# Four chained attention layers beside a recurrent scan: one tile's cross-attention moved out of the scan, two bursts of exponentials made one, the first queries stacked on TensorE

## The chip, the cores and the metric

The kernel runs on the 8 cores of one Trainium2 chip, in one launch. The metric is the device time of the slowest core, in microseconds. Each core has TensorE (PE; PEld is its weight load), VectorE (DVE), ScalarE (ACT), GpSimd (POOL) and SyncE (SP, which here only issues transfers). Each engine works through its own list in order; semaphores join them.

## What is computed

Four layers follow each other on `x` (4 batches, 512 tokens, 128 features). Two cores share one batch: both compute all 512 tokens of L0 and L1, and from L2 on each owns every second token (256 of them, two tiles of 128).

```python
# L0: cross-attention (8 heads of 16) to 154 context rows, then a state space recurrence
x = residual + mha(layernorm(x), layernorm(ctx))
U = (layernorm(x) @ W_in.T + b_in) @ Bmat
s_t = silu(s_{t-1} @ A.T) + U_t                # 512 steps, 64 states, strictly serial
x = x + states @ Cmat + mod
# L1: cross-attention (16 heads of 8) to the context, then layernorm
# L2S: causal self-attention (16 heads of 8); L2X: cross-attention to the context; then an MLP with gelu
# L3: causal cross-attention (16 heads of 64) to the context
...
```

Every softmax subtracts the true maximum of its row, so each attention has two passes over its scores: first maxima, then scores, exponentials and products with the values.

## The kernel before, in words

**Order of work.** `make_plan` writes one list of steps (`add`), and each engine walks through that list and issues its share of each step, so the order in which steps are added is the order on every engine, SP and POOL among them. Tokens come in four blocks of 128 (`NB`) and, from L2 on, two own tiles (`NT`). A `None` in a list of items is a pause, a slot in which nothing of that list is added. `warm` is a matmul of 512 columns without use for the result, which keeps TensorE busy.

**Prelude.** Context and first block are normed, L0's keys and the first block's queries are projected, and the first block goes through L0, so that the recurrence can begin. Keys and queries are cut into three bf16 parts (`split3`), written to DRAM and loaded back in another layout (`split`: one write and one or more loads on SP's queue). After split number 1 (the first queries) SP issues the large loads of later parameters. The first block's attention comes from `run`, with `mixed` putting two `warm` into each pause; norms, turn and queries of the other three blocks and L0's values stand ahead of or behind it.

**Scan.** The 511 steps of the recurrence each are one tiny matmul (`scan`, L882) and one Silu on ScalarE (L1267), each waiting for the other. After every `scan` step the loop adds one item of other work: from `main` (the blocks' L0 rest, L1, and the preparation of L2S), or from `aside_work` (keys of L3, and tile 0's L2S and L2X, the list `tile`). After step 384 `aside_work` has precedence. Since exponentials need another function table than Silu, they are done in bursts (`burst`): the recurrence pauses, all scores of a batch go through, each followed by a `warm`, and the recurrence goes on. There are five: L0's blocks 1 to 3, L1's blocks 0 and 1, tile 0's L2S, and `JOINED`, in which L1's block 2 and tile 0's L2X wait for each other (`JOIN`) and go together. Probabilities stay in `PR` (8 slots, `FULLS`) until the products take them.

**Tail.** After the scan the last block runs through L1, tile 1 through L2S (`halves`) and L2X, then MLP and L3: the list `main`. Its queries are brought into their layout not through DRAM but by TensorE (`stack`, 24 matmuls with the 0/1 matrix `PLACE`). The list `beside` (MLP and L3 of tile 0, 35 items) is laid into it by the table `TAIL`: behind item k of `main` come so many items of `beside` and so many `warm`. `PLACE` lies in the space of L0's queries, so it is loaded in the scan's middle (`places`, step 256).

The planner also keeps `aside(layer, b)`: the tile whose attention uses its own PSUM bank and buffers during the scan.

Of the kernel before, what the change touches and what calls it, by code (L numbers as in the profile page):

```python
# [26 lines left out]
BF16 = mybir.dt.bfloat16  # L27
# [30 lines left out]
FULLS, LEFTS = 8, 3  # L58
# [84 lines left out]
class Step:  # L143
# [18 lines left out]


def make_plan():
# [11 lines left out]
    full_used, left_used = [0] * FULLS, [0] * LEFTS  # L176
    scanning = [False]
    order, turned_for = {}, {}

# [11 lines left out]
    def aside(layer, b):  # L191

        return layer in (L2S, L2X) and b == 0
# [37 lines left out]
    def split(layer, what, first, n):  # L231

        slot = count["sp"] % SLOTS
        add("split", layer, what, first, n, loads[slot], sp=1)
        loads[slot] += 3 if what == "k" and not layer.own_keys and layer.per_tile == 2 else layer.per_tile
        for b in range(first, first + n) if what == "q" or layer.own_keys else [0]:
            needs[what, layer.name, b] = (slot, loads[slot])
# [112 lines left out]
    def attend(layer, b, unit):  # L350
# [6 lines left out]
        def step(part):  # L357
# [6 lines left out]
            i = o_bank(layer, b, p)  # L364
            add("attend", layer, b, unit, part, at, left, opens, i, o_last[i], values, last, a=int(last))
# [4 lines left out]
            if closes:  # L370
                add("attended" if layer.wide else "attended_out", layer, b, p, i, count["a"], aside(layer, b), o=1)
                o_last[i] = count["o"]
        return [] if layer.wide and kind == "left" else [lambda part=part: step(part) for part in range(n_parts)]

    def attended(layer, b, by="dve"):
# [3 lines left out]
        return [None, weighed, None, later("attendedT", layer, b, by, aside(layer, b), g1=1), None]  # L379
# [45 lines left out]

    def table(function):
# [8 lines left out]
    def warm_between():  # L435
# [8 lines left out]
    attention = run([(L0, 0)])  # L444
    at = len(L0.max_banks(0)) + 1
    emit(mixed(attention[:at] + [later("prebias", "L0bo", "x", 0, NB, xd=1), later("probs")] + attention[at:] +
               [back(L0, 0, 1), None] + state_input(0, 1) + [project(L0, "q", "x", 1, rest, "dve")]))


# [1247 lines left out]
```

## Time and profile before

| | |
|---|---|
| time, median of 3 runs | 501.83 us (501.4 to 501.94) |
| profiled execution: its own time | 502.05 us |
| its span on the slowest core (core 4) | 499.9 us |
| spans of the 8 cores | 496.6 to 499.9 us |
| PE busy / PEld / DVE / ACT / POOL | 452.6 / 253.3 / 193.1 / 156.5 / 28.2 us |
| first scan matmul, last Silu on core 4 | 45.26 us, 362.86 us |

The time is that of the slowest core, with about 2 us around its span. A busy TensorE says little here: warming matmuls fill it. What counts is the chain: prelude (0 to 45), scan (45 to 363), tail (363 to the end), one after the other. In rows of the timeline the first number is the start, the second the duration of the group, and the bracket is the time for which that engine sat idle before it, with what ended it.

### The profile page before, as it was taken

How to read it: one execution, taken by the hardware profiler on the slowest of the kernel's cores; microseconds unless marked ns; L12 is line 12 of the kernel's file. 1: busy time of each engine (PE TensorE's matmuls, PEld its weight loads, DVE VectorE, ACT ScalarE, POOL GpSimd, SP SyncE). 2: the span in 40 equal slices, each digit the busy share in tenths (PEclk: the TensorE clock that was granted, in tenths of full speed). 3: DMA queues.
4: the chain of work that ended last, by engine and by line, in shares of the span. 5: the costliest groups of instructions: out<-in, count | busy, mean ns of one | idle time of the engine just before them, and what ended most of it. 6: DMA issues, size and time to landing. Idle time of an engine off the chain costs nothing.

```text
span 499.9 us, 9581 instructions; the slowest of 8 cores (496.6 to 499.9 us)
## 1 busy us (share of the span) xinstructions
PE 452.6 (91%) x3780; PEld 253.3 (51%) x3780; DVE 193.1 (39%) x575; ACT 156.5 (31%) x629; POOL 28.2 (6%) x60
## 2 busy tenths in 40 slices
PE   0388999999999999999999999999978889889996
PEld 0143455554445554445545554456545534447885
DVE  2545244432241620242513144512464783443632
ACT  1012325422335233335222623372333015123220
POOL 2207300000000000000000000000000000000000
PEclk9998999999999999999999999999999999979999
DMA  4493300300100020100020002000000100000000
GB/s 116 88 247 127 96 1 1 71 12 0 33 1 1 17 63 1 34 1 1 16 49 1 2 17 49 0 2 1 17 17 2 31 1 1 1 2 1 0 7 7
DMA packets 24388, 14.23 MB, mean 28 GB/s; under 512 B 20786, under 2 KB 23346, under 8 KB 24082
## 3 DMA queue, kind: packets, MB, share of 16 engines
q1 hardware_dynamic: 24056, 12.89, 10.0%
q10 hardware_dynamic: 288, 0.73, 0.5%
q8 instruction: 31, 0.51, 0.4%
q14 instruction: 13, 0.11, 0.1%
HBM read 10.19 MB, written 3.42 MB: 27 GB/s over the span
## 4 chain that ended last, share of the span: by engine, by line
PE 81%; DVE 8%; issue 5%; ACT 4%; DMA 1%; POOL 1%; DVEq 0%; POOLq 0%; ACTq 0%
PE bank L882 78%; DVE negmax L1476 2%; ACT L1267 1%; DMA context<-in_context 1%; ACT probs L1246 1%; POOL rstd L866 1%; PE bank L1117 1%; PE bank L914 1%; DVE stats L1335 1%; PE bank L1132 1%; DVE normed L1349 0%; PE bank L1201 0%; ACT L1246 0%; DVE parts L1295 0%; DVE normedT L1387 0%
## 5 line engine op out<-in xcount | busy, mean ns | idle before, releaser
L882 PE MATMUL bank<-warm_columns,warm_weights 128*128 128x128 bf16 (+2 forms) x1012 | 245.6, 311 | 3.0 <-ACT probs L1246 2.2
L882 PEld LDWEIGHTS bank<-states_and_inputs,params 128*65 128x65 f32 x1022 | 100.3, 135 | 127.0 <-ACT states_and_inputs L1267 117.1
L1267 ACT ACTIVATE states_and_inputs<-bank 64x1 f32<-64x1 f32 x511 | 83.9, 164 | 199.8 <-PE bank L882 199.8
L882 PE MATMUL bank<-states_and_inputs,params 128*65 128x1 f32 x1022 | 140.5, 206 | 0.9 <-ACT states_and_inputs L1267 0.6
L882 PEld LDWEIGHTS bank<-warm_columns,warm_weights 128*128 128x128 bf16 x1012 | 90.1, 113 | 14.8 <-issue 5.5
L1476 DVE TENSOR_REDUCE negmax<-bank 128x2 f32<-128x320 f32 (+4 forms) x100 | 53.4, 549 | 67.8 <-PE bank L882 67.5
L1246 ACT ACTIVATE probs<-bank 128x512 f32<-128x512 f32 x64 | 37.1, 596 | 30.5 <-PE bank L882 29.8
L866 POOL TENSOR_TENSOR rstd<-rstd 128x1 f32<-128x1 f32 (+2 forms) x19 | 11.3, 592 | 415.9 <-DVE rstd L1340 415.9
L882 PE MATMUL bank<-L_queries,L_keys 102*128 102x128 bf16 (+4 forms) x224 | 23.8, 250 | 2.0 <-DVE L_queries L1431 1.6
L882 PE MATMUL bank<-L_keys,L_queries 96*128 96x160 bf16 (+2 forms) x96 | 24.4, 330 | 1.0 <-DVE negmax L1476 0.7
L882 PEld LDWEIGHTS bank<-L_queries,L_keys 102*128 102x128 bf16 (+4 forms) x224 | 17.8, 127 | 9.4 <-issue 2.7
L1492 DVE COPY attended<-bank 128x512 f32<-128x512 f32 (+1 forms) x10 | 5.9, 585 | 39.6 <-PE bank L882 39.6
L882 PE MATMUL bank<-consts 128*128 128x512 bf16 (+3 forms) x56 | 18.3, 326 | 0.0
L1431 DVE CAST L_queries<-bank 3x512 bf16<-3x512 f32 (+1 forms) x14 | 9.8, 697 | 16.2 <-PE bank L882 16.2
L1509 DVE RECIPROCAL reciprocals<-bank 128x16 f32<-128x16 f32 (+2 forms) x20 | 4.4, 218 | 26.7 <-PE bank L1117 13.4
L1542 DVE TENSOR_TENSOR residual<-bank,residual 128x128 f32<-128x128 f32 (+1 forms) x10 | 3.2, 318 | 29.1 <-PE bank L882 29.1
L882 PEld LDWEIGHTS bank<-L_keys,L_queries 96*128 96x128 bf16 (+1 forms) x96 | 10.9, 130 | 5.8 <-DVE negmax L1476 2.6
L1492 DVE COPY L_attended<-bank 128x512 f32<-128x512 f32 x2 | 1.4, 692 | 27.1 <-PE bank L882 27.1
L882 PE MATMUL bank<-L2S_keys,L2S_queries 96*128 96x512 bf16 x24 | 9.1, 384 | 2.3 <-issue 1.2
L882 PE MATMUL bank<-consts,negmax_parts 128*6 128x128 bf16 (+2 forms) x98 | 10.1, 232 | 0.7 <-issue 0.7
L914 PE MATMUL bank<-params,normed 128*128 128x128 f32 x12 | 3.3, 340 | 8.2 <-DVE normed L1349 8.2
L1307 DVE TENSOR_SCALAR L_keys<-bank,params 64x160 f32<-64x160 f32 x16 | 6.1, 383 | 10.3 <-PE bank L882 10.2
(170 smaller groups left out, 422.1 us busy)
## 6 DMA issues: line engine op xcount, KB each, us to landing
params<-in_params SPq DMA_DIRECT2D x1, 2125.0 KB, 16.9
parts_dram<-parts SPq DMA_DIRECT2D x10, 192.0 KB, 2.2
params<-in_params SPq DMA_DIRECT2D x1, 1670.0 KB, 11.4
L2S_keys<-parts_dram SPq DMA_DIRECT2D x8, 96.0 KB
parts_dram<-parts SPq DMA_DIRECT2D x3, 240.0 KB, 2.5
consts<-in_consts SPq DMA_DIRECT2D x1, 672.0 KB, 17.8
parts_dram<-parts SPq DMA_DIRECT2D x1, 576.0 KB, 3.2
L_queries<-parts_dram SPq DMA_DIRECT2D x1, 576.0 KB
```

The costliest lines, as they stand in the source:

```text
L866: nc.gpsimd.tensor_tensor(RS[0:p, 1, at:at + n], RS[0:p, 0, at:at + n], RS[0:p, 2, at:at + n], ALU.pow).then_inc(rstd_ready, 1)
L882: return nc.tensor.matmul(out, lhsT, rhs, start=start, stop=stop, skip_group_check=True)
L914: ins = nc.tensor.transpose(G0[:, b * C:(b + 1) * C], rows, ident())
L1117: ins = nc.tensor.transpose(G0[:, p * 128:(p + 1) * 128], OS[side][:, p * C:(p + 1) * C], ident())
L1132: nc.tensor.transpose(G1[:, 0:C], CTK[:, side, :], ident()).then_inc(g1_full, 1)
L1246: nc.scalar.activation(out, SBK[st.u % 2][:, 0:w], ACT.Exp).then_inc(p_ready, 1)
L1267: nc.scalar.activation(ZU[0:S, t:t + 1], SCAN[0:S, t:t + 1], ACT.Silu).then_inc(silu_ready, 1)
L1307: return nc.vector.tensor_scalar(out, in_, scale, bias, ALU.mult, ALU.add)
L1335: ins = nc.vector.bn_stats(ST[0:p, at + b, :], src[0:p, first + b, :])
L1431: nc.vector.tensor_copy(*negmax_rows(st)).then_inc(g0_free if st.args[-1] else g1_free, 1)
L1476: nc.vector.tensor_reduce(NMX[:, slot, h0:h0 + n_h], MB[i][:, 0:n_h * n].rearrange("p (h n) -> p h n", h=n_h), AXX, ALU.max, negate=True). ...
L1492: nc.vector.tensor_copy(OS[side][:, 0:n], OB[i][:, 0:n]).then_inc(o_free, 1)
```

## The change

- **Bursts.** `aside` now holds L2S of tile 0 alone. Its scores no longer have a burst of their own; they wait (`JOIN`) for L1's block 2 and share its burst (`JOINED`). The burst then has 12 full units, so four slots of probabilities are lent by `Q3`, a buffer of the tail (`LENT`, `probs_full`).
- **Tail.** Tile 0's L2X keeps its projection and maxima in the scan; its scores, exponentials, products and output projection go to the tail (`streamed`, 16 items) ahead of the MLP in `beside`. `TAIL` is a new table: 51 items of `beside` instead of 35, and 76 `warm` instead of 92.
- **Prelude.** The first queries are stacked by TensorE. The list is `main`, with values, norm, turn and queries of the other blocks laid in by a table `PRELUDE` (8 items, 27 `warm`). `PLACE` has its own space and is loaded at the start. The large parameter loads come behind split number 0 (the keys). L0's loads back from DRAM are two of half the rows each, with an order of rows that fits the stacked one. POOL's second group of fills comes one norm earlier.
- **Pauses.** Seven more ahead of L0's remaining blocks, two more ahead of own queries, ten ahead of tile 0's L2S maxima, five ahead of its L2X maxima; an empty item that held a slot is now a plain pause.
- `hold` and `release` are checks of the planner and issue nothing.

```diff
-FULLS, LEFTS = 8, 3
+FULLS, LEFTS, LENT = 8, 3, 4
 TAIL = {
-    4: (0, 3), 5: (0, 2), 6: (1, 0), 8: (1, 0), 12: (0, 1), 14: (0, 1), 15: (2, 1), 17: (1, 0), 19: (1, 0),
-    23: (1, 1), 25: (0, 1), 27: (0, 1), 28: (1, 0), 33: (2, 0), 34: (1, 1), 36: (0, 1), 39: (0, 2), 40: (0, 2),
...
+    1: (2, 0), 2: (0, 1), 4: (1, 0), 5: (2, 0), 7: (6, 0), 8: (2, 0), 10: (1, 1), 11: (1, 0), 13: (0, 2), 14: (2, 0),
+    15: (0, 1), 16: (1, 0), 17: (1, 0), 18: (0, 1), 19: (2, 0), 22: (1, 0), 24: (1, 2), 25: (0, 1), 26: (2, 0),
...
+PRELUDE = {
+    0: (0, 1), 4: (0, 2), 6: (0, 1), 7: (0, 1), 13: (1, 1), 14: (1, 0), 15: (2, 3), 18: (0, 1), 19: (0, 1),
+    21: (0, 1), 23: (0, 5), 28: (1, 0), 37: (1, 1), 38: (0, 2), 39: (0, 2), 41: (0, 2), 43: (0, 1), 45: (0, 1),
+    47: (1, 1), 49: (1, 0)}
...
-    full_used, left_used = [0] * FULLS, [0] * LEFTS
+    full_used, left_used = [0] * FULLS + [None] * LENT, [0] * LEFTS
...
-        return layer in (L2S, L2X) and b == 0
+        return layer is L2S and b == 0
...
-        pause = [None] * 2 if layer.own_keys else [nothing] if (layer, b) in ((L1, NB - 2), (L2X, 0)) else [None]
+        pause = [None] * 2 if layer.own_keys else [None]
...
+    def merge(main, beside, table):
+        for k, item in enumerate(main):
+            n_beside, n_warm = table.get(k, (0, 0))
+            emit([item] + beside[:n_beside] + [warm] * n_warm)
+            beside = beside[n_beside:]
...
-    emit(norm("c", 0, CB) + norm("x", 0, 1) + [later("ctx_turn", g0=1), later("biases"), later("operand", L0)] +
-         key_prep(L0) + [turn(L0, "x", 0, 1), project(L0, "q", "x", 0, 1, "act")] + norm("x", 1, rest) +
-         [turn(L0, "x", 1, rest)] + value_prep(L0) + [warm] * 4)
...
+    main = norm("c", 0, CB) + norm("x", 0, 1) + [later("ctx_turn", g0=1), later("biases"), later("operand", L0)] + key_prep(L0) + \
+        [turn(L0, "x", 0, 1), project(L0, "q", "x", 0, 1, "stack")] + stack(L0, 0) + [None] + run([(L0, 0)]) + [back(L0, 0, 1), None]
+    main += state_input(0, 1)
+    beside = [item for item in value_prep(L0) + norm("x", 1, rest) + [turn(L0, "x", 1, rest), later("prebias", "L0bo", "x", 0, NB, xd=1),
+              later("probs"), project(L0, "q", "x", 1, rest, "dve")] if item]
+    merge(main, beside, PRELUDE)
...
-        own = [None, None] + own_queries(b // PER_BATCH, by) if b % PER_BATCH == PER_BATCH - 1 else []
+        own = [None] * (4 if by == "dve" else 2) + own_queries(b // PER_BATCH, by) if b % PER_BATCH == PER_BATCH - 1 else []
...
-    first = PAUSE + [None] * 8 + [x for b in range(1, NB) for x in slow_maxima(L0, b)] + \
+    first = PAUSE + [None] * 15 + [x for b in range(1, NB) for x in slow_maxima(L0, b)] + \
...
-    tile = PAUSE + slow_maxima(L2S, 0) + [burst((L2S, 0))] + products(L2S, 0) + front(L2X, 0, 1, "dve") + \
-        [later("prebias", "L2Xbo", "o", 0, 1, xd=1)] + PAUSE + slow_maxima(L2X, 0) + [JOIN] + products(L2X, 0)
-    JOINED = burst((L1, NB - 2), (L2X, 0))
+    tile = PAUSE + [None] * 10 + slow_maxima(L2S, 0) + [JOIN] + products(L2S, 0) + front(L2X, 0, 1, "dve") + \
+        [later("prebias", "L2Xbo", "o", 0, 1, xd=1)] + PAUSE + [None] * 5 + slow_maxima(L2X, 0)
+    JOINED = burst((L1, NB - 2), (L2S, 0))
...
-        if t == 2 * C:
-            add("places")
...
+    def streamed(layer, b):
+        out, waiting = [], []
+        for unit in layer.units(b):
+            out += [score(layer, b, unit)] + (waiting.pop(0) if len(waiting) == HELD else [])
+            waiting.append(attend(layer, b, unit))
+        return out + sum(waiting, []) + attended(layer, b) + [back(layer, b, 1)]
...
-    beside = [item for item in mlp(0) + wide(0) if item]
...
+    beside = [item for item in streamed(L2X, 0) + mlp(0) + wide(0) if item]
+    merge(main, beside, TAIL)
...
-        PLACE = QS[L0].rearrange("p g n -> p (g n)")[:, 0:3 * 8 * STACK].rearrange("p (i n) -> p i n", i=3 * 8)
+        PLACE = sb("places", [128, 3 * 8, STACK], BF16)
...
+            return PR[:, i, :] if i < FULLS else Q3[:, 4 * (i - FULLS) // 2:4 * (i - FULLS) // 2 + 2, :].rearrange("p t n -> p (t n)")
...
+            sp.dma_start(PLACE[:, :, :], places_dram.rearrange("p (i n) -> p i n", i=3 * 8)).then_inc(places_in, 16)
...
-                    for a in range(layer.per_tile):
-                        half = dram.rearrange("i (a d g) n -> a i d g n", a=layer.per_tile, d=layer.hd)[a]
+                    for a in range(2):
+                        half = dram.rearrange("i (a d g) n -> a i d g n", a=2, d=8)[a]
...
-                    if st.sp == 1:
+                    if st.sp == 0:
...
-                    if st.ln in (2, 3):
+                    if st.ln in (1, 3):
...
+                    parameters(f"{layer.name}wv")
...
+                    dve.wait_ge(bias_ready, 1)
...
-    nc = bacc.Bacc("TRN2", target_bir_lowering=False, num_devices=CORES)
+    nc = bacc.Bacc("TRN2", target_bir_lowering=False, num_devices=CORES, dynamic_dma_scratch_size=8192)
```

## Rows read from the trace of the kernel before

**Rows 1.** The cores: span, mean granted TensorE clock

```profile
core 4: 499.9 us, clock 0.990
die 1 (median of its cores): 497.3 us, clock 0.993
```

**Rows 2.** The page's costliest groups: the scan's Silu

```profile
L1267 ACT ACTIVATE states_and_inputs<-bank 64x1 f32<-64x1 f32 x511 | 83.9, 164 | 199.8 <-PE bank L882 199.8
```

**Rows 3.** Timeline of ScalarE in the scan: an ordinary step

```profile
100.60 0.16 ACT L1267 ACTIVATE states_and_inputs<-bank 64x1 f32<-64x1 f32 x1 [0.37 <-PE bank L882]
```

**Rows 4.** Timeline of the burst of tile 0's L2S, the Silu ahead and behind

```profile
278.05 0.16 ACT L1267 ACTIVATE states_and_inputs<-bank 64x1 f32<-64x1 f32 x1 [0.37 <-PE bank L882]
...
281.66 0.39 PE L882 MATMUL bank<-L2S_queries,L2S_keys 102*128 102x128 bf16 x4
...
282.32 0.39 PE L882 MATMUL bank<-L2S_queries,L2S_keys 102*128 102x128 bf16 x4
...
284.89 1.28 ACT L1267 ACT_TABLE_LOAD   x1
...
286.18 0.17 ACT L1267 ACTIVATE states_and_inputs<-bank 64x1 f32<-64x1 f32 x1
```

**Rows 5.** Timeline of the joined burst: Silu, first L2X scores, Silu

```profile
328.19 0.16 ACT L1267 ACTIVATE states_and_inputs<-bank 64x1 f32<-64x1 f32 x1 [0.37 <-PE bank L882]
...
331.98 0.41 PE L882 MATMUL bank<-L2X_queries,L2X_keys 102*64 102x128 bf16 x8
...
336.51 0.16 ACT L1267 ACTIVATE states_and_inputs<-bank 64x1 f32<-64x1 f32 x1
```

**Rows 6.** Timeline: a scan step behind four attention products

```profile
287.39 0.16 ACT L1267 ACTIVATE states_and_inputs<-bank 64x1 f32<-64x1 f32 x1 [0.52 <-PE bank L882]
```

**Rows 7.** Timeline: tile 0's L2S queries loaded, its first maxima

```profile
255.09 1.50 SPq L780 DMA_DIRECT2D L2S_queries<-parts_dram  x2
...
259.34 0.38 PE L882 MATMUL bank<-L2S_keys,L2S_queries 96*128 96x512 bf16 x1 [0.82 <-issue]
```

**Rows 8.** Timeline of the prelude, from the first queries on

```profile
15.91 0.37 ACT L1215 ACTIVATE projected<-bank,scaled_bias 128x128 f32<-128x128 f32 x1 [2.74 <-PE bank L882]
...
17.20 0.34 SPq L785 DMA_DIRECT2D L_keys<-parts_dram  x1
...
18.91 0.86 POOL L866 TENSOR_TENSOR rstd<-rstd 128x3 f32<-128x3 f32 x1 [8.21 <-DVE rstd L1340]
19.81 0.86 DVE L1349 TENSOR_SCALAR normed<-residual,mean_var,rstd 128x128 f32<-128x128 f32 x3 [0.98 <-POOL rstd L866]
...
23.92 1.89 PE L882 MATMUL bank<-warm_columns,warm_weights 128*128 128x512 bf16 x4
...
26.31 1.69 DVE L1476 TENSOR_REDUCE negmax<-bank 128x3 f32<-128x480 f32 x3 [1.40 <-PE bank L882]
...
29.47 1.01 PE L882 MATMUL bank<-consts,negmax_parts 128*3 128x128 bf16 x8
```

**Rows 9.** Timeline of the tail's first stage, the last block's L1

```profile
367.20 1.51 PE L882 MATMUL bank<-parts,L_queries 128*96 128x128 bf16 x24 [1.24 <-issue]
...
368.75 0.69 DVE L1404 CAST L_queries<-bank 96x512 bf16<-96x512 f32 x1
...
369.56 0.88 DVE L1476 TENSOR_REDUCE negmax<-bank 128x2 f32<-128x320 f32 x2
...
377.70 1.14 ACT L1246 ACTIVATE probs<-bank 128x512 f32<-128x512 f32 x2
...
381.55 0.69 DVE L1492 COPY attended<-bank 128x512 f32<-128x512 f32 x1 [1.41 <-PE bank L882]
...
383.28 0.29 DVE L1510 TENSOR_TENSOR attended_tok<-bank,reciprocals 128x128 f32<-128x128 f32 x1
```

**Rows 10.** Core 4 by stretch: busy time of each engine, then granted clock

```profile
440.00:445.00 5.00, 3.73 (x18) 1.61 (x18) 2.81 (x9) 0.59 (x1) 0.00 (x0) 0.67 0.01 2
445.00:450.00 5.00, 4.85 (x56) 3.81 (x56) 0.00 (x0) 2.70 (x5) 0.00 (x0) 0.65 0.01 3
```

More of the change, by code:

```diff
@@ L175, in make_plan, with hold, release @@
     o_last = [0, 0, 0]
-    full_used, left_used = [0] * FULLS, [0] * LEFTS
+    full_used, left_used = [0] * FULLS + [None] * LENT, [0] * LEFTS
     scanning = [False]
     order, turned_for = {}, {}
+    held = {}
+    def hold(what, owner):
+        assert held.setdefault(what, owner) == owner, (what, owner)
+    def release(what, owner):
+        assert held.pop(what) == owner
     def add(kind, *args, **events):
@@ L234, in split @@
         add("split", layer, what, first, n, loads[slot], sp=1)
-        loads[slot] += 3 if what == "k" and not layer.own_keys and layer.per_tile == 2 else layer.per_tile
+        loads[slot] += 3 if what == "k" and not layer.own_keys and layer.per_tile == 2 else 2
         for b in range(first, first + n) if what == "q" or layer.own_keys else [0]:
@@ L364, in step @@
             i = o_bank(layer, b, p)
+            hold(("attended", i), (layer, b))
             add("attend", layer, b, unit, part, at, left, opens, i, o_last[i], values, last, a=int(last))
@@ L371, in step @@
                 add("attended" if layer.wide else "attended_out", layer, b, p, i, count["a"], aside(layer, b), o=1)
+                release(("attended", i), (layer, b))
+                if not layer.wide:
+                    hold(("heads first", aside(layer, b)), (layer, b))
                 o_last[i] = count["o"]
@@ L378, in weighed, with turned @@
             add("weigh", layer, o_last[o_bank(layer, b, 0)], aside(layer, b), g0=1)
-        return [None, weighed, None, later("attendedT", layer, b, by, aside(layer, b), g1=1), None]
+            release(("heads first", aside(layer, b)), (layer, b))
+            hold(("tokens first", aside(layer, b)), (layer, b))
+        def turned():
+            add("attendedT", layer, b, by, aside(layer, b), g1=1)
+            release(("tokens first", aside(layer, b)), (layer, b))
+        return [None, weighed, None, turned, None]
     def back(layer, first, n):
@@ L424, in emit @@
                 item()
+    def merge(main, beside, table):
[3 more added lines that the diff above has]
+            beside = beside[n_beside:]
+        assert not beside
     def table(function):
@@ L572, in make_plan @@
     main += mlp(1)[:before_gelu] + [table("Gelu")] + mlp(1)[before_gelu:] + wide(1)
-    beside = [item for item in mlp(0) + wide(0) if item]
-    for k, item in enumerate(main):
-        n_beside, n_warm = TAIL.get(k, (0, 0))
-        emit([item] + beside[:n_beside] + [warm] * n_warm)
-        beside = beside[n_beside:]
-    assert not beside
+    beside = [item for item in streamed(L2X, 0) + mlp(0) + wide(0) if item]
+    merge(main, beside, TAIL)
     return plan, dict(count)
@@ L765, in _ @@
                     layer, what, first, n, loaded = st.args
-                    w, s, rows = width(layer, what, n), st.sp % SLOTS, STACK // layer.per_tile
+                    w, s, rows = width(layer, what, n), st.sp % SLOTS, STACK // 2
                     at = PARTS_AT[s]
@@ L867, in _ @@
                                             ALU.pow).then_inc(rstd_ready, 1)
-                    if st.ln in (2, 3):
+                    if st.ln in (1, 3):
                         pool.wait_ge(rstd_ready, st.ln + 1)
-                        for name in FILLS[EARLY:EARLY + 3] if st.ln == 2 else FILLS[EARLY + 3:]:
+                        for name in FILLS[EARLY:EARLY + 3] if st.ln == 1 else FILLS[EARLY + 3:]:
                             fill(name)
@@ L1244, in _ @@
                     w = layer.packs * C if unit[0] == "left" else 4 * C
-                    out = PL[:, i, 0:w] if unit[0] == "left" else PR[:, i, :]
+                    out = PL[:, i, 0:w] if unit[0] == "left" else probs_full(i)
                     nc.scalar.activation(out, SBK[st.u % 2][:, 0:w], ACT.Exp).then_inc(p_ready, 1)
```

15 lines of the change are left out of this document (6 added, 9 removed), and 15 rows, old and new, of the table TAIL.

## The prediction, made before the changed kernel was run

> **What bounds the kernel now.** I read the cores first: the time is that of core 4, whose span is 2.6 us over the median of its die, at a slightly lower mean clock [rows 1]. Next the page: TensorE is busy nearly all the time, but much of that is `warm`, so the share says nothing; what says something is the Silu of the scan, 511 times, idle for 199.8 us and always released by TensorE [rows 2]. An ordinary step is 0.37 + 0.16 = 0.53 us [rows 3]; 511 of them are 271 us, more than half of the span, and no edit touches that. So I went through the timeline for every step that is longer than 0.53: those are the five bursts, a few steps that hold a large item, and a few waits. Ahead of the scan stands the prelude, behind it the tail. All three lie one after the other on the path, so what each gains or loses counts in full.
>
> **The joined burst.** Before, L2S's burst lasts from one Silu to the next, 278.05 to 286.18, 8.13 us [rows 4], and L1 with L2X 328.19 to 336.51, 8.32 us [rows 5]. In the first, TensorE sets the pace: a unit (scores, mask, one `warm`) every 0.66 us [rows 4]. After the change L1's half is as before and hands over at 331.98, 3.79 us into the burst [rows 5]; then come eight units of L2S, 8 x 0.66 = 5.3 us; then the last exponential, 1.14 / 2 = 0.57 [rows 9], and the table load back, 1.28 [rows 4]: 10.9 us. Two bursts of 16.45 become one of 10.9, and the step that held the first still costs its 0.53: a gain of 5.0 us. From below: if an L2S unit shared the bank turnover of two layers it could be 0.1 us slower each, gain 4.2; from above, if ScalarE's 0.57 set the pace, 5.7. I take 5.0, as the units are the same as in rows 4. The lent slots cost nothing: `Q3` is first written by `project3`, at item 52 of the tail.
>
> **What else changes in the scan.** L2X's products leave it: four steps with four products each, which take 0.52 instead of 0.37 us of idle time, 0.15 more [rows 6], and a transpose step of about 0.1: 0.7 us. The first maxima of L2S wait for its queries: TensorE stands 0.82 us at 259.34, 4.25 us after the load was issued [rows 7]. Ten more pauses (5.3 us) put the maxima behind the landing: 0.8 us. The pauses themselves are empty steps of 0.53 that the scan has anyway. Room remains: `aside_work` needs some 70 steps behind the joined burst, and the burst falls near step 435 of 511 (384 + 7 items + 16 pauses + 25 for the maxima, a few lost to precedence). Scan: 5.0 + 0.7 + 0.8 = 6.5 us gained, 5.0 to 8.0.
>
> **The prelude.** Before, the first queries go by DRAM, but that is not what the first maxima wait for: TensorE and DVE work through the other blocks' norm and turn, the values and four `warm` (1.89 us), and the first reduction comes at 26.31 [rows 8]. After: the projection is done when ScalarE read it before, 15.91 [rows 8]; DVE scales it (0.37) and, after copying the first values (TensorE needs until about 16.7 for them), cuts it into parts, which is the 1.24 us that TensorE waits ahead of a stack [rows 9]: 18.2. Then `PRELUDE` puts the remaining values (0.8) and the other blocks' statistics (1.2) on DVE: 20.2; the norm there waits for POOL, 0.86, and takes 0.86 [rows 8]: 22.1; only then does DVE copy the second half of the stack, 0.69 [rows 9], and reduce: 22.9. That is the price of the place: the copy is queued behind a norm that waits for POOL. The keys are no limit: their load is issued at 17.20 as before [rows 8], and with the 4.25 us of rows 7 it has landed by 21.5; the second half adds one issue of 0.34. So 26.31 becomes 22.9, 3.4 us. Reductions (1.69) and the cut of the maxima bring 25.4, but six `warm` at 1.89 / 4 = 0.47 stand ahead of the transpose in TensorE's list and may hold it to 26.4, against 29.47 [rows 8]: 3.1 to 4.1. The turn of the other blocks now stands between the scores, about 0.6 lost. Behind that the order is as before. I take 3.0 gained. Bounds: 1.0, if all `warm` and the inserted turn lie on the path, and 5.5, if DVE reaches the second copy without waiting for POOL, so that the first reduction follows the landing of the keys.
>
> Hidden edits: the load of `PLACE` is issued at the head of SP's list behind context, `x` and constants, so nothing that the first norms need is behind it, and it has until 18 us; SP is idle until the keys' write. The parameter loads move 3 us forward, behind the keys. The remaining queries' write stands behind those loads as before, and seven more pauses (3.7 us) cover an earlier scan. POOL's fills fall into 11 to 13 us, where POOL has nothing else; DVE could be held by them for some tenths. The new waits of TensorE for `L0wv` and of DVE for the biases are for things that landed before. No transfer is issued by POOL, so its smaller scratch costs nothing.
>
> **The tail.** The 16 items of L2X stand among items 1 to 14 of the tail. The five scores and eight attention items fit largely into the pauses where TensorE waited for DVE (1.24 us ahead of the stack, rows 9), since ScalarE starts its table load (1.28, rows 4) at the last Silu and then needs 5 x 0.57: the last product ends near 368.9, and the stacks shift by some 0.3 to 0.7 us. The cost is behind that. On DVE the copy of L2X's products (0.69, as in rows 9) comes ahead of the stack's second copy (0.69); then the bias, the reciprocals and the product with them (0.29 and about as much, rows 9); and TensorE's list has the transpose `attT` of L2X at item 11, ahead of the first maxima at item 14. So the last block's first maxima wait for a chain of tile 0: 368.9 + 0.7 + 0.7 + 0.3 + 0.6 + the transpose and two `warm`, 0.8, + 0.3 to the reduction: 372.3 instead of 369.56 [rows 9]. That is 2.7 us. Then DVE is the bound for eight reductions of 0.44 [rows 9], and it now also adds L2X's output (0.3), and takes the statistics and norm of the MLP (0.7 and 0.35), which before were done ahead of the first reduction: 1.4 more. Given back: three `warm` fewer ahead of the second half of L2S's maxima, and a score of L3 that no longer stands ahead of tile 1's output projection: about 1.0. Net 3.1 us lost. Bounds: 0.5, if DVE has the time between; 6, if nearly all of the added 5 us on TensorE and the extra table load lie on the path.
>
> Here the table loads can be weighed against a rule. The row shows the load at 284.89 for 1.28 us and the Silu at 286.18 right behind it [rows 4]. The Trainium skill (ScalarE: Activation LUTs, What ACT_TABLE_LOAD costs) says that a switch to another set takes 1.28 us for the load and 1.38 us for a drain, 2.66 in all. By the row the switch that the tail gains (Silu, then exponentials, then gelu) delays the first exponential by 1.28. By the skill's figure it would be 2.66, an estimate that would put the stacks another 1.4 us later. I go by the row.
>
> **The slowest core.** Core 4 runs at half clock, 1.2 instead of 2.4 GHz, for (0.33 + 0.35) x 5 x 2 = 6.8 us between 440 and 450 [rows 10], where tile 1's L2X begins and TensorE has little to do; most of its 2.6 us over the other cores arise there [rows 1, 10]. `TAIL` has 23 `warm` instead of 15 at items 132 to 149, just there. If the drop goes, the slowest core gains up to 2.6; I take 2.2. If it stays, 0.
>
> **Sum.** -6.5 - 3.0 + 3.1 - 2.2 = -8.6 us. From the profiled 502.05 us that is 493.4; from the median, 0.2 lower. I say 493.3.
>
> **The rivals.**
> - *The clock still drops on some core*, there or in the thinner first stage of the tail: 495.5. For it: a drop on one core of eight is enough. Against: the more `warm` are where it dropped.
> - *L2X lies on the path in full*: 6 instead of 3.1, 496.5, or with the drop 498.5. For it: TensorE goes by its list and waits at `attT`. Against: the gaps of rows 9.
> - *Prelude or tail better*: 5.5 gained, or a tail for 0.5: 490.7. It takes that DVE isn't held by the norm, or isn't the bound.
> - *The switch has a drain* that this trace doesn't show: the exponentials in the tail later by as much again as the load, 1.3 [rows 4], 494.7. Rows 4 show none. It is the rule of the Trainium skill named above.
> - *Slower*: the clock falls for long. In the tail's first stage TensorE now waits in its own list for DVE. In rows 10 a drop of 6.8 us cost 2.6 us, 0.38 each; the whole gain of 8.6 is gone from 23 us at half clock on, and with 26 us the kernel takes 503. Against it: L1's stage before had pauses of over 1 us and was granted full clock.
> - *No change*: an extra wait of SP or POOL eats the gain; nothing in the profile points to it.
>
> **How the numbers follow.** Forecast 0.45, drop stays 0.22, L2X in full 0.10, better 0.12, drain 0.04, slower 0.04, no change 0.03. Within 0.2% (1.0 us) is about what a measurement of this kernel can't tell from no change. Faster 0.93, same 0.03, slower 0.04. The range holds the first five cases but their ends: 489.5 to 498.0; the likeliest alone is 492 to 495.
>
> **What would show it.** One burst fewer, and a last one of about 10.9 us; no wait at L2S's first maxima; first reduction in the prelude near 22.9 and the scan's first Silu near 42.6; last Silu near 353.4; first reduction in the tail 9.4 us behind it instead of 6.7; full clock on all cores in L2X of tile 1. Wrong would make it: a joined burst paced by something else, keys or `PLACE` landing later than 22 us, a tail whose first stage costs nothing or twice as much, a new drop of the clock.

## The result, and the profile after

The changed kernel takes 499.13 us in the median of 13 runs (497.68 to 501.13), the kernel before, run beside it, 501.99 us (500.76 to 503.07): a ratio of 0.9943 [0.9927, 0.9959], 0.6% faster. The forecast was 493.3 us with a range of 489.5 to 498.0. The sign is right; the time lies 5.8 us over the forecast and 1.1 us over the range. The profiled execution, taken apart below, has 499.58 us. Two runs of the kernel before (513.41 and 516.4 us, beside experiments 5, 8 and 11), in which four and two cores ran at a lower clock than the rest, are left out of every figure.

The cores first, as in [rows 1]: span, granted TensorE clock.

```profile
core 4: 488.1 us, clock 0.997
core 5: 497.6 us, clock 0.976
die 0 (median of its cores): 494.6 us, clock 0.983
die 1 (median of its cores): 492.3 us, clock 0.988
```

Before, all spans lay within 3.3 us (496.6 to 499.9). Now they lie 9.5 us apart, and the order is nearly that of the clock. Core 4 gained 11.8 us, against the 8.6 that were forecast; the slowest core is now core 5 and sets the time. This is no property of a core: in the 13 runs six different cores are the slowest, and core 4, the fastest here, is the slowest in five of them. The page is that of core 5: the granted clock in 40 slices of 12.4 us (9 is nearly full, 5 is half), and the chain that ended last, by engine and by line (its beginning).

```profile
PEclk9957999999999999999999999999989899999999
...
PE 82%; DVE 7%; ACT 4%; DMA 4%; issue 2%; POOL 0%; SPq 0%; DVEq 0%; ACTq 0%
```

The clock is low in the third and fourth slice (25 to 50 us, the prelude) and twice near 370 to 395 (the tail's first stage). Core 5 and core 4 taken by stage, beside the prediction:

| | predicted | core 5 | core 4 |
|---|---|---|---|
| first reduction in the prelude | 22.9 | 25.86 | 23.09 |
| first Silu | 42.6 | 46.39 | 38.87 |
| joined burst, Silu to Silu | 10.9 | 10.95 | 10.95 |
| last Silu | 353.4 | 357.12 | 349.35 |
| first reduction of the tail behind it | 9.4 | 9.51 | 9.51 |
| last Silu to the end | 137.8 | 140.5 | 138.8 |

(137.8: the forecast's 493.4 less 2.15 us around the span and 353.4.) Core 5 is late by 3.8 us at the first Silu, by nothing more in the scan, and by 2.7 us in the tail.

**Scan.** Timeline of core 5, ScalarE and TensorE: L2S's first maxima, then the joined burst with the Silu on both sides.

```profile
265.64 0.38 PE L919 MATMUL bank<-L2S_keys,L2S_queries 96*128 96x512 bf16 x1
...
303.63 0.16 ACT L1305 ACTIVATE states_and_inputs<-bank 64x1 f32<-64x1 f32 x1 [0.37 <-PE bank L919]
...
307.42 0.38 PE L919 MATMUL bank<-L2S_queries,L2S_keys 102*128 102x128 bf16 x4
...
308.08 0.39 PE L919 MATMUL bank<-L2S_queries,L2S_keys 102*128 102x128 bf16 x4
...
313.29 1.28 ACT L1305 ACT_TABLE_LOAD   x1
314.58 0.16 ACT L1305 ACTIVATE states_and_inputs<-bank 64x1 f32<-64x1 f32 x1
```

The first maxima have no bracket, so nothing was waited for (0.82 us in [rows 7]). The L2S units come every 0.66 us inside the joined burst as they did alone. The scan is 310.2 to 311.1 us long on the eight cores, before 316.9 to 317.7.

**Prelude.** The chain of waits of core 5: start, duration, what.

```profile
1.18 9.66 DMA residual<-in_x
...
19.66 5.54 DMA L_keys<-parts_dram
```

Two transfers stand in the chain that the prediction had as harmless. `x` lands at 10.84; its first statistics begin at 9.3 to 11.1 us on the eight cores, before at 8.1 to 9.5. The keys' load ends 6.5 us after its issue. What TensorE does meanwhile, in the timeline of core 5:

```profile
18.72 1.65 SPq L826 DMA_DIRECT2D L_keys<-parts_dram  x2
20.41 0.52 SPq L829 DMA_DIRECT2D params<-in_params  x1
...
25.24 0.58 PE L919 MATMUL bank<-L_keys,L_queries 96*128 96x160 bf16 x3 [2.69 <-DMA L_keys<-parts_dram]
...
27.49 2.72 PE L919 MATMUL bank<-warm_columns,warm_weights 128*128 128x512 bf16 x6 [0.47 <-DVE negmax L1515]
```

And of core 4:

```profile
17.94 1.64 SPq L826 DMA_DIRECT2D L_keys<-parts_dram  x2
...
22.64 0.38 PE L919 MATMUL bank<-L_keys,L_queries 96*128 96x160 bf16 x3 [0.49 <-DMA L_keys<-parts_dram]
...
24.45 1.46 PE L919 MATMUL bank<-warm_columns,warm_weights 128*128 128x512 bf16 x6 [0.34 <-DVE negmax L1515]
```

The same six `warm` take 1.46 us on core 4 and 2.72 on core 5. Core 5 by stretch (columns as in [rows 10]; the granted clock is the third number from the end, and 0.50 is 1.2 GHz):

```profile
24.00:28.00 4.00, 2.29 (x11) 1.28 (x12) 1.90 (x5) 0.00 (x0) 0.00 (x0) 0.63 1.03 339
28.00:32.00 4.00, 3.21 (x18) 1.26 (x20) 1.21 (x4) 0.59 (x1) 0.00 (x0) 0.50 1.09 176
32.00:36.00 4.00, 3.68 (x39) 2.89 (x39) 0.92 (x2) 1.58 (x3) 0.00 (x0) 0.59 0.89 313
...
44.00:48.00 4.00, 4.00 (x16) 2.11 (x17) 1.98 (x3) 1.71 (x4) 3.83 (x4) 0.50 0.00 0
```

From the first reduction to the first Silu core 5 takes 46.39 - 25.86 = 20.5 us, core 4 takes 38.87 - 23.09 = 15.8.

**Tail.** Timeline of core 4 (full clock until its first burst): last Silu, L2X's exponentials, the end of L2X's chain, the last block's first reduction, L1's exponentials.

```profile
349.35 0.16 ACT L1305 ACTIVATE states_and_inputs<-bank 64x1 f32<-64x1 f32 x1 [0.37 <-PE bank L919]
349.54 1.28 ACT L1284 ACT_TABLE_LOAD   x1
350.83 0.60 ACT L1284 ACTIVATE probs_left<-bank 128x512 f32<-128x512 f32 x1
...
358.29 0.29 DVE L1344 TENSOR_SCALAR attendedT<-bank 128x128 f32<-128x128 f32 x1 [0.42 <-PE bank L1170]
358.86 0.49 DVE L1515 TENSOR_REDUCE negmax<-bank 128x2 f32<-128x320 f32 x1 [0.28 <-PE bank L919]
...
367.83 0.60 ACT L1284 ACTIVATE probs_left<-bank 128x512 f32<-128x512 f32 x1 [1.06 <-PE bank L919]
```

L1's exponentials begin 18.5 us behind the last Silu; before it was 14.3. On cores 0, 2, 3 and 5 of the changed kernel, where half clock falls into this stage, it is 19.6 to 19.7. In L2X of tile 1 every core now has full clock.

### The profile page after: what moved, and what is told of

Same layout as the page of the kernel before. It is cut to its first block, busy times and chain, and to the rows that moved or that the text cites. A ratio compares the mean times of both kernels' runs of the same rounds, so it can differ in the third digit from the quotient of the medians.

```text
span 497.6 us, 9584 instructions; the slowest of 8 cores (488.1 to 497.6 us)
## 1 busy us (share of the span) xinstructions
PE 454.3 (91%) x3793; PEld 254.4 (51%) x3793; DVE 193.9 (39%) x575; ACT 155.6 (31%) x628; POOL 28.1 (6%) x60
## 4 chain that ended last, share of the span: by engine, by line
PE 82%; DVE 7%; ACT 4%; DMA 4%; issue 2%; POOL 0%; SPq 0%; DVEq 0%; ACTq 0%
PE bank L919 80%; DMA residual<-in_x 2%; DVE negmax L1515 1%; DMA L_keys<-parts_dram 1%; ACT L1305 1%; PE bank L1155 1%; PE bank L951 1%; ACT probs L1284 1%; PE bank L1170 1%; DMA parts_dram<-parts 0%; ACT probs_left L1284 0%; POOL rstd L903 0%; ACT L1284 0%; PE bank L1239 0%; ACT L_queries L1284 0%
## 5 line engine op out<-in xcount | busy, mean ns | idle before, releaser
L919 PE MATMUL bank<-warm_columns,warm_weights 128*128 128x512 bf16 (+2 forms) x1001 | 243.6, 312 | 9.2 <-DMA params<-in_params 6.4
L919 PE MATMUL bank<-states_and_inputs,params 128*65 128x1 f32 x1022 | 140.8, 207 | 0.7 <-ACT states_and_inputs L1305 0.4
L919 PEld LDWEIGHTS bank<-warm_columns,warm_weights 128*128 128x128 bf16 x1001 | 88.9, 113 | 21.0 <-issue 7.3
L1284 ACT ACTIVATE probs<-bank 128x512 f32<-128x512 f32 x56 | 32.9, 596 | 30.2 <-PE bank L919 29.3
L919 PE MATMUL bank<-L_keys,L_queries 96*128 96x160 bf16 (+2 forms) x96 | 25.7, 341 | 3.6 <-DMA L_keys<-parts_dram 2.7
L919 PE MATMUL bank<-L_queries,L_keys 102*128 102x128 bf16 (+4 forms) x224 | 23.8, 250 | 1.8 <-DVE L_queries L1470 1.6
L919 PEld LDWEIGHTS bank<-L_keys,L_queries 96*128 96x128 bf16 (+1 forms) x96 | 11.1, 134 | 7.1 <-DMA L_keys<-parts_dram 3.0
L1548 DVE RECIPROCAL reciprocals<-bank 128x16 f32<-128x16 f32 (+2 forms) x20 | 4.3, 217 | 23.9 <-PE bank L919 13.5
L1345 DVE TENSOR_SCALAR L_keys<-bank,params 64x160 f32<-64x160 f32 x16 | 6.1, 383 | 10.4 <-PE bank L919 10.2
L919 PE MATMUL bank<-L2S_queries,L2S_keys 102*128 102x128 bf16 x96 | 9.3, 219 | 0.8 <-DVE L2S_queries L1470 0.8
L919 PE MATMUL bank<-normedT,params 128*128 128x128 f32 (+1 forms) x24 | 7.6, 405 | 2.4 <-DVE normedT L1425 2.4
## 6 DMA issues: line engine op xcount, KB each, us to landing
places<-in_places SPq DMA_DIRECT2D x1, 576.0 KB, 10.4
```

The source lines that it names most:

```text
L919: return nc.tensor.matmul(out, lhsT, rhs, start=start, stop=stop, skip_group_check=True)
L1284: nc.scalar.activation(out, SBK[st.u % 2][:, 0:w], ACT.Exp).then_inc(p_ready, 1)
L1345: return nc.vector.tensor_scalar(out, in_, scale, bias, ALU.mult, ALU.add)
L1548: link(nc.vector.reciprocal(REC[:, 0:n], w[:, :, layer.hd]))
```

## The experiments

Times are medians. The kernel before, run beside them, gave 502.4 us (with 1 to 4), 502.8 (6, 7, 9, 10) and 502.2 (5, 8, 11); ratios are to it. Experiment 1 has ten runs, experiment 2 six, the others four each.

**1. The prelude undone.** The order of before comes back, with the first queries by DRAM, the large parameter loads behind them and `PLACE` behind those. The loads back from DRAM stay as in the change, two of half the rows each.

```diff
-    merge(main, beside, PRELUDE)
+    emit(norm("c", 0, CB) + norm("x", 0, 1) + [later("ctx_turn", g0=1), later("biases"), later("operand", L0)] +
+         key_prep(L0) + [turn(L0, "x", 0, 1), project(L0, "q", "x", 0, 1, "act")] + norm("x", 1, rest) +
...
-                    if st.sp == 0:
+                    if st.sp == 1:
...
+                        sp.dma_start(PLACE[:, :, :], places_dram.rearrange("p (i n) -> p i n", i=3 * 8)).then_inc(places_in, 16)
```

> The changed kernel with the prelude of before (first queries by DRAM, parameter loads behind the second split, the places loaded behind all parameters). Theory (the new prelude gains nothing on the slowest cores, because its loads collide): first Silu of the scan at 43.7 to 45.6 us on every core again, scan 310.7, tail 139 to 140.5, time within 1.5 us of the changed kernel's 499.1. My prediction's step (the new prelude gains 3.0 us in full): this kernel is 3 us slower than the changed one, 502.

Measured 504.01 us (501.64 to 506.4), ratio 1.0031 [1.0002, 1.006]. First Silu 45.3 to 48.3, scan up to 314.2. That is 4.9 us over the changed kernel, more than either theory said, but it is no price of the prelude, since this is not quite the prelude of before. Its first maxima wait for the load of the first queries, 1.1 to 2.0 us on the eight cores; in the kernel before no core waits there, and its first Silu was at 43.7 to 45.6. Inside the scan cores 1, 2, 3 and 5 show half clock at 214 to 229 us; on core 2 it begins as a wait of 1.04 us for a load of queries ends, at 215.06. Against the kernel before itself, the new prelude brings the median first Silu of the eight cores from 44.6 to 43.3 us and the latest from 45.6 to 46.4. So on the slowest core of the profiled execution it gains nothing, and this experiment does not show what it is worth.

**2. `PLACE` issued when `x` is there.**

```diff
+            sp.wait_ge(x_in, 16)
             sp.dma_start(PLACE[:, :, :], places_dram.rearrange("p (i n) -> p i n", i=3 * 8)).then_inc(places_in, 16)
```

> The changed kernel, but SP issues the load of the places only when x has landed. Theory (that load shares the DMA engines with x and delays it): first statistics of x at 8.0 to 9.5 us as before instead of 9.3 to 11.1, all of the prelude 1.5 us earlier, time 497.5. Rival (x is late for another reason): statistics stay at 9.3 to 11.1 and the time at 499.

**3. The large parameter loads issued when the keys have landed.**

```diff
                     if st.sp == 0:
+                        sp.wait_ge(stacked[0], 32)
```

> The changed kernel, but SP issues the large parameter loads only when the first keys have landed. Theory (those loads, now right behind the keys' load, slow the keys): the first maxima come under 4.3 us after the keys' load is issued instead of 4.7 to 6.5, at 22 to 23 us, TensorE keeps full clock from 24 to 32 us on most cores, and the time is 495.5. Rival (the keys' load takes that long by itself, or the half clock comes from the order of the prelude): first maxima at 22.6 to 25.4 as now and 499.

**4. Both.**

> Both edits of the loads together. Theory: the gains add, first Silu at 38 to 40 us on every core, time 494. Rival (order or clock, not loads): 499, first Silu still spread over 39 to 46.

| | us | ratio | statistics of `x` | first maxima | first Silu |
|---|---|---|---|---|---|
| changed | 499.13 | 0.9943 [0.9927, 0.9959] | 9.3 to 11.1 | 21.9 to 25.4 | 38.9 to 46.4 |
| `PLACE` later | 498.35 | 0.9900 [0.9853, 0.9947] | 8.7 to 10.0 | 21.3 to 23.9 | 38.9 to 44.7 |
| parameters later | 494.98 | 0.9857 [0.9827, 0.9888] | 9.7 to 11.1 | 21.9 to 23.8 | 39.3 to 41.4 |
| both | 493.22 | 0.9822 [0.9790, 0.9855] | 8.7 to 10.1 | 20.9 to 22.6 | 38.8 to 39.8 |

`PLACE` behind `x` brings `x` most of the way back to where it was (8.1 to 9.5), but saves only 0.8 us in the median, not clear of noise (its six runs lie between 493.51 and 499.05): the keys still collide. Holding the parameters saves 4.2 us. Timeline of core 5 with both, to be held against the rows above:

```profile
17.51 1.65 SPq L827 DMA_DIRECT2D L_keys<-parts_dram  x2
...
21.75 0.34 SPq L831 DMA_DIRECT2D params<-in_params  x1
21.78 0.38 PE L921 MATMUL bank<-L_keys,L_queries 96*128 96x160 bf16 x3 [0.99 <-DMA L_keys<-parts_dram]
...
23.96 1.46 PE L921 MATMUL bank<-warm_columns,warm_weights 128*128 128x512 bf16 x6 [0.35 <-DVE negmax L1517]
```

The keys' load now takes 21.78 - 17.51 = 4.3 us from issue, as the prediction had assumed (4.25). That 493.22 us is the time that it forecast is luck: the first Silu comes 2.8 to 3.8 us ahead of the forecast's 42.6, and the tails, 139.3 to 142.5 us, are 1.5 to 4.7 us over its 137.8.

**5. Is it the wait, or the clock behind the wait?** The loads stay as in the change; twelve more `warm` fill the wait.

```diff
 PRELUDE = {
-    0: (0, 1), 4: (0, 2), 6: (0, 1), 7: (0, 1), 13: (1, 1), 14: (1, 0), 15: (2, 3), 18: (0, 1), 19: (0, 1),
+    0: (0, 1), 4: (0, 2), 6: (0, 1), 7: (0, 1), 13: (1, 1), 14: (1, 0), 15: (2, 3), 18: (0, 13), 19: (0, 1), 21: (0, 1),
```

> The changed kernel as it is, with twelve more warming matmuls (12 x 0.21 = 2.5 us at full clock) in TensorE's list ahead of the first maxima, where TensorE sat 2.69 us waiting for the keys on the slowest core. The loads are not touched. Theory of the clock: the wait for the keys stays, but the half clock that follows it at 24 to 36 us goes; first Silu on the cores that had it falls from 43.0 to 46.4 us to 41 to 43.5 us, and the time from 499.1 to about 496.5 us; a core whose keys land early loses up to 2 us. Rival: it is the late landing alone that costs; then first Silu stays at 45 to 46 us on the slowest cores and the time at 499 us.

Measured 496.44 us (495.75 to 496.82), ratio 0.9883 [0.9864, 0.9903]. Timeline of core 0 in this kernel, then of core 0 in the changed kernel:

```profile
22.85 2.97 PE L919 MATMUL bank<-warm_columns,warm_weights 128*128 128x512 bf16 x13
25.66 0.37 PE L919 MATMUL bank<-L_keys,L_queries 96*128 96x160 bf16 x3
...
27.43 1.46 PE L919 MATMUL bank<-warm_columns,warm_weights 128*128 128x512 bf16 x6 [0.34 <-DVE negmax L1515]
```

```profile
24.71 0.38 PE L919 MATMUL bank<-L_keys,L_queries 96*128 96x160 bf16 x3 [1.91 <-DMA L_keys<-parts_dram]
...
26.50 2.71 PE L919 MATMUL bank<-warm_columns,warm_weights 128*128 128x512 bf16 x6 [0.21 <-DVE negmax L1515]
```

The first maxima come 0.95 us later, and the first Silu still 0.6 us earlier (42.9 against 43.5); on core 5 it is 42.8 against 46.4. No core has half clock at 24 to 32 us any more. So of the 4.2 us of experiment 3 about 2.7 are the clock that fell while TensorE waited, and by difference about 1.5 the wait, an estimate from three medians.

**6. More `warm` at the end of the prelude** (both loads moved; here and in 7 to 11).

```diff
-    21: (0, 1), 23: (0, 5), 28: (1, 0), 37: (1, 1), 38: (0, 2), 39: (0, 2), 41: (0, 2), 43: (0, 1), 45: (0, 1),
+    23: (0, 5), 28: (1, 0), 37: (1, 1), 38: (0, 2), 39: (0, 2), 41: (0, 6), 43: (0, 4), 45: (0, 2), 47: (1, 1),
```

> The kernel with both loads moved and eight more warming matmuls at the end of the prelude (around the norm and the turn that stand before the first Silu), where all cores still show half clock at 32 to 44 us. Theory of the clock: full clock granted at 32 to 44, first Silu near 38.3 us instead of 38.8 to 39.8, no scan steps of 0.67 us at the beginning, about 1 us gained: 492 us. Rival: the warming matmuls stand on the path themselves, and the time is 493.5 to 495 us.

Measured 491.36 us (490.27 to 492.58), ratio 0.9770 [0.9745, 0.9794], with experiment 8 the best of all. The half clock at 32 to 44 us is gone on all cores, first Silu 37.3 to 38.7, and the spans stand together again:

```profile
die 0 (median of its cores): 487.5 us, clock 0.996
die 1 (median of its cores): 487.5 us, clock 0.997
```

**7. More `warm` in the tail's first stages.**

```diff
-    15: (0, 1), 16: (1, 0), 17: (1, 0), 18: (0, 1), 19: (2, 0), 22: (1, 0), 24: (1, 2), 25: (0, 1), 26: (2, 0),
-    28: (0, 2), 32: (1, 0), 37: (1, 0), 39: (0, 1), 40: (0, 2), 50: (0, 1), 52: (1, 1), 53: (1, 0), 54: (0, 1),
...
+    15: (0, 2), 16: (1, 1), 17: (1, 1), 18: (0, 2), 19: (2, 0), 20: (0, 1), 21: (0, 1), 22: (1, 0), 24: (1, 2),
+    25: (0, 1), 26: (2, 0), 28: (0, 2), 32: (1, 0), 37: (1, 0), 39: (0, 1), 40: (0, 2), 46: (0, 3), 47: (0, 2),
...
```

> The kernel with both loads moved and eighteen more warming matmuls in the tail (one each at seven of the early steps, eleven around steps 46 to 60), where the cores show half clock at 360 to 368 and 380 to 388 us. Theory of the clock: those drops go, the tail is 137.5 to 138.5 us on all cores instead of 139.3 to 142.6, the time 490 to 491.5 us. Rival: each warming matmul (0.21 us at full clock) lies on the path, up to 3.8 us more, and the time is 494 us or more.

Measured 493.79 us (492.07 to 496.76): nothing gained over 493.22. The half clock at 360 to 388 went as expected, and the tail is 139.4 to 139.9 us on six cores, longer than the theory said: L1's exponentials begin 18.95 to 19.0 us behind the last Silu on every core, where the kernel without these `warm` has 18.5 at full clock and 19.6 to 19.7 with the drop. They cost 0.5 us where the clock would have stayed and save 0.7 where it would have fallen. The other two cores (141.2, 142.4) had half clock at another place, from 484 or from 395 us on.

**8. Experiments 6 and the early half of 7 together.**

> The kernel with both loads moved and the eight warming matmuls of the prelude, and seven more early in the tail (one each at seven of steps 14 to 21). Theory: no half clock ahead of the tail's first burst, so that burst begins 18.9 us behind the last Silu on every core instead of 18.45 or 19.5; 491 us, at best 0.5 us less than without the seven. Rival: the seven lie on the path and nothing is saved: 491.5 to 492.5 us.

Measured 491.48 us (491.0 to 492.85): the same as 6. No core has half clock ahead of the tail's first burst, and that burst begins 19.0 us behind the last Silu, as the theory said; but in experiment 6 seven cores of eight had no drop there either, so nothing was left to save. The time is the theory's, the gain is not there.

**9. Without tile 0's L2X in the tail.** The kernel leaves out the 16 items, so tile 0's result lacks L2X.

```diff
-    beside = [item for item in streamed(L2X, 0) + mlp(0) + wide(0) if item]
+    beside = [item for item in [nothing] * 16 + mlp(0) + wide(0) if item]
```

> The kernel with both loads moved, and without tile 0's L2X: its scores, its exps' sums, its products, its turn and its output projection are left out of the tail (16 items of the list replaced by nothing), so tile 0's result lacks that head. Theory: what the tail gained in length is L2X's own work on the way to the first reduction; without it the tail falls from 139.3 to 142.6 us back to the 134.5 to 137.0 of the kernel before, and the time to 488 to 489 us. Rival: not the added items but the new order of what stands beside them (and half clock while TensorE has too little to do) lengthens the tail; then it stays at 137 us or more and the time at 491 us or more.

Measured 493.88 us (491.34 to 496.16), no less than with L2X. Timeline of core 0, last Silu and L1's first exponentials:

```profile
350.73 0.16 ACT L1307 ACTIVATE states_and_inputs<-bank 64x1 f32<-64x1 f32 x1 [0.37 <-PE bank L921]
...
365.96 0.60 ACT L1286 ACTIVATE probs_left<-bank 128x512 f32<-128x512 f32 x1 [1.06 <-PE bank L921]
```

On cores 0 and 1, at full clock in the tail's first stages, L1's exponentials begin 15.2 us behind the last Silu and the tail is 135.7 and 135.6 us long. Against 14.3 and 134.7 before and 18.5 and 138.7 with L2X, L2X's own work, its table load with it, is 3.1 us of the path and the new order around it 0.9. The first reduction is back at 6.7 us. But the other six have half clock there, and with it 136.9 to 140.8 us: on four of them it begins 5 us behind the last Silu, where the kernels with L2X in its place have none before 11. TensorE lost the work that kept its clock up. Both theories were half right.

**10. L2X later in the tail.** The last three items of L2X (`weigh`, transpose, output projection) and, behind them in `beside`, the first 14 of tile 0's MLP and L3 are moved.

```diff
-    1: (2, 0), 2: (0, 1), 4: (1, 0), 5: (2, 0), 7: (6, 0), 8: (2, 0), 10: (1, 1), 11: (1, 0), 13: (0, 2), 14: (2, 0),
...
+    1: (2, 0), 2: (0, 1), 4: (1, 0), 5: (2, 0), 7: (6, 0), 8: (2, 0), 10: (0, 1), 13: (0, 2), 15: (0, 1), 18: (0, 1),
+    24: (0, 2), 25: (0, 1), 26: (1, 0), 28: (0, 2), 31: (1, 0), 34: (2, 0), 37: (1, 0), 39: (1, 1), 40: (2, 2),
...
```

> The kernel with both loads moved, and of tile 0's L2X everything from the weights of its products on moved from tail steps 10 to 53 to steps 26 to 56, so that less of it stands ahead of the tail's first reduction. Theory (what stands ahead of the first reduction sets the tail's length): first reduction near 7 us behind the last Silu instead of 9.5, tail 2 to 2.5 us shorter, time near 491 us. Rival: the work is moved and not removed, it is met again later in the tail on VectorE, and the time stays at 493 us.

Measured 499.78 us (499.53 to 500.38), worse than either side expected. Timeline of core 0, ScalarE, and then one of its stretches:

```profile
366.79 0.60 ACT L1285 ACTIVATE probs_left<-bank 128x512 f32<-128x512 f32 x1 [1.91 <-PE bank L920]
...
370.72 1.28 ACT L1311 ACT_TABLE_LOAD   x1
373.84 1.14 ACT L1311 ACTIVATE mlp_hidden<-bank,params 128x128 f32<-128x128 f32 x4 [1.83 <-PE bank L920]
```

```profile
380.00:384.00 4.00, 1.78 (x7) 1.20 (x8) 2.39 (x11) 0.00 (x0) 0.71 (x2) 0.50 0.00 0
```

The last block's exponentials do begin earlier, 15.9 us behind the last Silu (350.91), on the other cores 16.6 to 17.3. But the gelu, which needs L2X's result, now falls behind them instead of ahead, and TensorE stands thinner behind that: 13.7 to 23.9 us of half clock on a core instead of 6.8 to 13.7. The tail is 145.1 to 147.5 us long. How much of that is the late gelu and how much the clock, no run separates.

**11. The 15 `warm` of before around tile 1's L2X** (otherwise as 6).

```diff
...
-    134: (0, 1), 135: (0, 1), 136: (0, 5), 137: (0, 1), 138: (0, 1), 140: (0, 3), 145: (0, 4), 148: (0, 1),
...
+    135: (0, 1), 136: (0, 5), 137: (0, 2), 138: (0, 1), 141: (0, 1), 143: (0, 1), 145: (0, 2), 146: (0, 1), 152: (1, 0),
...
```

> The kernel with both loads moved and the eight warming matmuls of the prelude, but around tile 1's L2X in the tail the 15 warming matmuls of the kernel before, at its places, instead of 23. Theory: these eight are why the drop at 436 to 450 us of the kernel before is gone; it comes back near 425 to 440 us on at least two cores, with a tail 1.5 to 2.5 us longer there, and the time is 493 to 494 us. Rival: the drop went for another reason; then none comes back, the tail is the 138.7 to 139.9 us that it was or up to 1 us less, and the time 490.5 to 491.5 us.

Measured 492.48 us (491.83 to 493.45), 1.1 over experiment 6; the two spreads touch. Core 4 by stretch in this kernel, then in that of experiment 6:

```profile
428.00:432.00 4.00, 2.89 (x13) 1.24 (x14) 3.34 (x10) 0.28 (x1) 0.00 (x0) 0.87 0.00 0
432.00:436.00 4.00, 3.85 (x31) 2.08 (x30) 0.70 (x1) 2.01 (x4) 0.00 (x0) 0.71 0.02 4
```

```profile
428.00:432.00 4.00, 2.88 (x13) 1.04 (x14) 3.35 (x10) 0.28 (x1) 0.00 (x0) 1.00 0.00 0
432.00:436.00 4.00, 3.82 (x40) 2.62 (x41) 0.70 (x1) 2.27 (x4) 0.00 (x0) 1.00 0.01 4
```

The drop is back on six of the eight cores, 77 to 87 us behind the last Silu, where the kernel before had it on four (440 to 450 us on core 4, last Silu 362.86). On cores 2 and 4, which have no other drop, the tail is 139.4 instead of 138.7 us: this drop costs 0.7 us.

## Why the prediction was wrong, point by point

**The scan was right.** Joined burst 10.95 for 10.9, no wait at L2S's first maxima, 6.5 us gained for 6.5 (median of the cores, 317.2 to 310.7). Its upper bound of 8.0 was not made of its own terms, which give 7.2 at most; nothing hung on it.

**The step that failed first is the "hidden edits" of the prelude**: that nothing the first norms need is behind `PLACE`, and that the keys have landed by 21.5 with the 4.25 us of rows 7. Behind `x` in the list is not behind it in time: the loads run side by side, `PLACE` being issued 8.7 us ahead of `x`'s landing; `x` came over 1 us later, and experiment 2 gave most of that back. The Trainium skill (DMA: Bandwidth & Descriptors, Queues, rings and completion order) says that transfers of one issuing engine do not complete first in, first out. No row here shows one that overtakes: `PLACE` landed behind `x`, in the order of issue, and what cost time is that both were under way at once. And 4.25 us is about what the keys take with less beside them (experiment 4: 4.3); beside the parameter loads, which the change had moved right behind them, it is 6.5 on core 5 and 4.7 on core 4. The first reduction so comes at 25.86 instead of 22.9, 3.0 us, of which some 1.0 is the late `x` (DVE had copied the stack at 23.9) and 2.0 the keys.

**What that wait set off was not in the sum at all.** TensorE sat for 2.69 us, half clock followed, and from the first reduction to the first Silu core 5 took 20.5 us where core 4 took 15.8. The prediction had 19.7 there, since it took the rest of the prelude as it was before. So that part was too dear by 3.9 us at full clock, and a drop of the clock more than took it back. The rows show one reason: the kernel before ran the beginning of this stretch at half speed, although its clock column reads 1.00 there (last section). Its four `warm` take 1.89 us in [rows 8], 0.47 each, and the prediction took that for their price; on core 4 of the changed kernel six take 1.46, 0.24 each, and the eight matmuls on `negmax_parts` 0.61 us instead of 1.01. How much of the 3.9 us this makes, no run separates. The mechanism forecast for the stack itself was right: DVE is held by the norm that waits for POOL, copies, and reduces, at 23.09 on core 4. Undisturbed, the new prelude gains 6.7 us on core 4 (45.6 to 38.9), beyond the upper bound of 5.5, which did not follow from its premise: a first reduction behind keys that land at 21.5 gains 4.8 at most.

**The tail** starts as predicted (9.51 for 9.4; without L2X it is 6.7, experiment 9). The 1.4 us behind that came as well. The 1.0 to be given back came ahead of the second half of L2S, but it was lost again. Timeline of ScalarE at full clock: that half's first exponentials and L2X's, on core 6 before (last Silu 362.50) and on core 7 of the changed kernel (355.84).

```profile
419.76 0.60 ACT L1246 ACTIVATE probs<-bank 128x512 f32<-128x512 f32 x1 [2.76 <-PE bank L882]
...
443.80 0.60 ACT L1246 ACTIVATE probs_left<-bank 128x512 f32<-128x512 f32 x1 [0.84 <-PE bank L882]
```

```profile
416.24 1.90 ACT L1284 ACTIVATE probs<-bank 128x512 f32<-128x512 f32 x3 [2.20 <-PE bank L919]
...
440.96 0.60 ACT L1284 ACTIVATE probs_left<-bank 128x512 f32<-128x512 f32 x1 [0.84 <-PE bank L919]
```

The first begins 3.1 us later behind the last Silu (60.4 for 57.3), where L1's exponentials were 4.2 later. From it to the second it is 24.7 us instead of 24.0: 0.7 lost where the eight more `warm` stand, which the prediction put at nothing. That they are the cause is not shown, as no run of the new order has 15 there at full clock. At the end the tail is 138.7 against 134.5 to 134.9 before, 4.0 for 3.1. Experiment 9 parts it into 3.1 for L2X's work and 0.9 for the order.

**The slowest core** is the second step that failed. The mechanism held: 23 instead of 15 `warm` did remove the drop in tile 1's L2X (experiment 11). But the sum booked 2.2 us as if the slowest core then ran at full clock. The prelude had a new drop on five cores (25 to 35 us) and the tail's first stage on seven; in the tail it cost core 5 1.8 us (140.5 for 138.7). The first rival had said this for the tail at 495.5 us, but no case had it for the prelude, and so the range was too narrow.

On core 5 it adds up: 3.0 for the keys' wait and `x`, 0.8 for the rest of the prelude, 2.7 for the tail (0.9 work, 1.8 clock), in all 6.5, against 497.6 - 491.2 = 6.4 between the measured and the predicted span.

**The drain** is settled too: by the rule of the Trainium skill weighed in the prediction (ScalarE: Activation LUTs, What ACT_TABLE_LOAD costs) the tail's first exponential would come 2.66 us behind the last Silu. The row has the load at 349.54 for 1.28 and the exponential at 350.83. The measurement decides, 1.28 us and no drain; the rival that hung on that rule is out.

## What to carry to other kernels

A bulk load that is issued "behind" a small urgent one can still slow it; hold it by a semaphore until the urgent one has landed, which here was worth 5.9 us for two lines of code. When an edit opens a wait of TensorE, count the wait and also what runs at half clock behind it, on every core and in more than one run, since the drops move from core to core; filling such a wait with idle matmuls won back more than half of its price here. And work taken from TensorE in a thin stage can cost its clock: look at the granted clock of every core in each stage before and after an edit.

## What the runs showed of the hardware that was not expected

- `PLACE` takes 10.4 us to land when it is issued 1 us behind `x`, and 3.5 us when it is issued once `x` has landed. The transfers of the changed kernel and of experiment 6 (KB, us to landing):

```profile
places<-in_places SPq DMA_DIRECT2D x1, 576.0 KB, 10.4
```

```profile
places<-in_places SPq DMA_DIRECT2D x1, 576.0 KB, 3.5
```

- Leaving out work made no core's tail shorter than 135.6 us, and three cores' tails as long as with it, through the clock alone (experiment 9).
- The granted clock can read full where the matmuls are slow. In the kernel before, core 4, the column has 1.00 at 28 to 32 us, while eight matmuls on `negmax_parts` take 1.01 us there [rows 8]. On core 4 of the changed kernel they take 0.61:

```profile
28.00:32.00 4.00, 3.21 (x24) 1.51 (x22) 2.62 (x8) 0.86 (x2) 0.00 (x0) 1.00 1.21 284
```

```profile
25.84 0.61 PE L919 MATMUL bank<-consts,negmax_parts 128*3 128x128 bf16 x8
```

  Hold the clock column against the duration of a matmul whose size is known.
